# One more feature looked up by matmul, four gathers fewer, and other waits and queues in a recommendation tower

**Profiler page.** How to read it: one execution, slowest core, us unless ns; L and a number is a source line. 1 busy time by engine, 2 the same in 40 slices (tenths; PEclk the granted TensorE clock), 3 DMA queues, 4 the chain that set the end, 5 groups by cost and what they waited for, 6 DMA issues and landing times.

```text
span 106.1 us, 2514 instructions
## 1 busy us (share of the span) xinstructions
PE 97.7 (92%) x980; PEld 81.9 (77%) x980; DVE 73.2 (69%) x161; ACT 62.0 (58%) x146; POOL 63.4 (60%) x69
## 2 busy tenths in 40 slices
PE   5999989399999999999999889979999989998982
PEld 2358868178888888888888889979899979997970
DVE  3099999994699899999991799970523913298210
ACT  4177466961787787795606789922570943196221
POOL 5278777777777777777877777777777700000000
PEclk9999999967999999999999999999999999999999
DMA  2998689987646897999311122222211200000000
GB/s 39 263 358 316 212 213 294 314 263 278 234 169 137 295 260 137 277 398 327 100 49 49 54 54 56 59 60 54 56 49 49 56 25 0 9 0 0 6 0 1
DMA packets 6494, 14.78 MB, mean 139 GB/s; under 512 B 1681, under 2 KB 2193, under 8 KB 6482
## 3 DMA queue, kind: packets, MB, share of 16 engines
q1 hardware_dynamic: 4418, 10.62, 31.8%
q0 software_dynamic: 1920, 3.94, 12.6%
q10 hardware_dynamic: 144, 0.05, 0.4%
HBM read 14.61 MB, written 0.00 MB: 138 GB/s over the span
## 4 chain that ended last, share of the span: by engine, by line
PE 66%; DMA 9%; POOL 8%; DVE 7%; issue 4%; ACT 4%; DVEq 0%
PE gram_ps L562 12%; PE gram_ps L525 10%; PE gram_ps L530 9%; POOL emb L385 8%; PE mlp_ps L591 8%; DVE z_sb L268 6%; PE mlp_ps L525 6%; PE mlp_ps L530 6%; PE turn_ps L543 5%; DMA emb<-in_tbl_dram,ids_sb 5%; PE mlp_ps L631 4%; DMA ids_sb<-in_ids_dram 3%; PE mlp_ps L567 3%; PE mlp_ps L639 2%; ACT z_sb L268 2%
## 5 line engine op out<-in xcount | busy, mean ns | idle before, releaser
L385 POOL DMA_INDIRECT emb<-in_tbl_dram,ids_sb x60 | 61.9, 1032 | 20.5 <-issue 18.0
L485 DVE TENSOR_SCALAR hot<-ids_bc,row_f 125x1024 fp32r<-125x1024 int32 x43 | 30.2, 761 | 3.0 <-PE gram_ps L530 2.4
L268 DVE COPY z_sb<-gram_ps 32x128 f32<-32x128 f32 (+1 forms) x64 | 17.0, 266 | 11.5 <-PE gram_ps L562 10.6
L268 ACT COPY z_sb<-gram_ps 32x128 f32<-32x128 f32 (+1 forms) x64 | 15.7, 245 | 8.3 <-PE gram_ps L562 7.6
L525 PE MATMUL gram_ps<-hot,upper_sb 125*128 125x512 f32 x64 | 18.1, 430 | 0.0
L562 PE MATMUL gram_ps<-embT 128*64 128x56 f32 x512 | 16.2, 223 | 1.0 <-DVE z_sb L268 0.6
L562 PEld LDWEIGHTS gram_ps<-embT 128*64 128x64 f32 x512 | 15.5, 138 | 1.9 <-issue 1.2
L530 PE MATMUL gram_ps<-hot,lower_sb 125*128 125x512 f32 x64 | 16.0, 392 | 0.0
L525 PEld LDWEIGHTS gram_ps<-hot,upper_sb 125*128 125x128 f32 x64 | 12.5, 202 | 2.6
L530 PEld LDWEIGHTS gram_ps<-hot,lower_sb 125*128 125x128 f32 x64 | 12.3, 192 | 2.7
L490 DVE TENSOR_TENSOR lower_sb<-tbl_sb,upper_sb 125x1024 fp32r<-125x1024 f32 (+2 forms) x13 | 13.7, 1067 | 0.2 <-ACT upper_sb L414 0.2
(11 more groups left out here) (50 smaller groups left out, 76.0 us busy)
## 6 DMA issues: line engine op xcount, KB each, us to landing
tbl_sb<-in_hot_tables_dram SPq DMA_DIRECT2D x9, 512.0 KB, 5.8
ids_bc<-in_ids_t_dram SPq DMA_DIRECT2D x11, 256.0 KB, 4.7
emb<-in_tbl_dram,ids_sb POOLq DMA_INDIRECT x60, 4.2
w1p_sb<-in_w_pairs_dram SPq DMA_DIRECT2D x1, 768.0 KB, 7.5
tbl_sb<-in_hot_tables_dram SPq DMA_DIRECT2D x1, 640.0 KB, 6.9
tbl_sb<-in_hot_tables_dram SPq DMA_DIRECT2D x2, 256.0 KB, 4.6
w_sb<-in_W_top_dram SPq DMA_DIRECT2D x1, 512.0 KB, 10.3
bot_sb<-in_bottom_t_dram SPq DMA_DIRECT2D x1, 256.0 KB, 6.9
```

The lines of the kernel that those rows point to most:

```text
L268: last = copy(dst.rearrange("p w b (k q) -> p w b k q", k=2), own)
L385: pool.indirect_dma_start(emb[:, t % 2, s, :], None, tbls[f], bass.IndirectOffsetOnAxis(ids_sb[:, t, f:f + 1], 0))\
L485: nc.vector.tensor_scalar(hot[0:OP, b, r:r + 2, :], ids_bc[0:OP, a, :, :], rows[0:OP, r:r + 1], None, ALU.is_equal).then_inc(hot_ready, 2)
```

**Timings so far.**

| | before |
|---|---|
| median of three runs | 108.28 us (107.54 to 109.66) |
| profiled execution, its own time | 107.97 us |
| span of the profiled execution | 106.1 us |
| PE busy | 97.7 us (92%) |
| VectorE (DVE) busy | 73.2 us (69%) |
| ScalarE (ACT) busy | 62.0 us (58%) |
| GpSimd (POOL) busy | 63.4 us (60%) |
| mean granted PE clock | 0.984 of full speed |

**Task.**

```python
e = jnp.stack([tbl_0[ids[:, 0]], ..., tbl_25[ids[:, 25]]], axis=1)        # (512, 26, 128)
all_emb = jnp.concatenate([r_bottom_output[:, None, :], e], axis=1)       # (512, 27, 128)
gram = jnp.einsum('bfd,bgd->bfg', all_emb, all_emb)
z = gram[:, _TRIU_I, _TRIU_J]                                             # 351 pairs
h = jnp.concatenate([z, r_bottom_output], axis=1)
h = jnp.maximum(h @ W_top1 + b_top1, 0.0)                                 # 512
h = jnp.maximum(h @ W_top2 + b_top2, 0.0)                                 # 256
return h @ W_top3
```

**Change tried.** Feature 25, with a table of 1250 rows, is looked up instead of gathered, as the twelfth lookup; 56 gathers are left, 14 a tile. GpSimd waits for lookup n before gather 4 + 3n (5 + 3n before), for the last two before gathers 39 and 43, and then for half grams 1 to 4 and the first two half layers. The load of `ids_sb`, which the gathers read, goes from ScalarE's queue to the head of SyncE's; the first broadcast of ids goes the other way. From the third lookup on the broadcast goes to 125 partitions instead of 128.

```diff
-ONEHOT = [1, 2, 3, 5, 7, 16, 18, 19, 20, 22, 24]
+ONEHOT = [1, 2, 3, 5, 7, 16, 18, 19, 20, 22, 24, 25]
-ORS = [8] * 10 + [10]
+ORS = [8] * 10 + [10] * 2
-PACE_HOT = {5 + 3 * n: n for n in range(1, NO + 1)}
-PACE_GRAM = {45: 1, 48: 3, 51: 4, 57: 5}
+PACE = {4 + 3 * n: ("hot", n) for n in range(1, NO - 1)}
+PACE.update({39: ("hot", NO - 1), 43: ("hot", NO), 46: ("gram", 1), 47: ("gram", 2), 49: ("gram", 3), 51: ("gram", 4),
+             53: ("l1", 1), 55: ("l1", 2)})
...
-                sp.dma_start(ids_bc[:, a, 0, :], ids_t[i:i + 1, :].to_broadcast([P, B])).then_inc(idbc_in[a], 16)
+
+                n = P if i < 2 else OP
+                if i > 0:
+                    sp.dma_start(ids_bc[0:n, a, 0, :], ids_t[i:i + 1, :].to_broadcast([n, B])).then_inc(idbc_in[a], 16)
...
+            sp.dma_start(ids_sb[:], ids.rearrange("(p t) f -> p t f", p=P)).then_inc(ids_in, 16)
             load_table(0)
...
-                        if t * NG + s in PACE_HOT:
-                            pool.wait_ge(hot_done, PACE_HOT[t * NG + s])
-                        if t * NG + s in PACE_GRAM:
-                            pool.wait_ge(gram_done, PACE_GRAM[t * NG + s])
+                        if t * NG + s in PACE:
+                            stage, n_done = PACE[t * NG + s]
+                            pool.wait_ge({"hot": hot_done, "gram": gram_done, "l1": l1_done, "l2": l2_done}[stage],
+                                         n_done)
...
         def _(act):
-            act.dma_start(ids_sb[:], ids.rearrange("(p t) f -> p t f", p=P)).then_inc(ids_in, 16)
+            act.dma_start(ids_bc[:, 0, 0, :], ids_t[0:1, :].to_broadcast([P, B])).then_inc(idbc_in[0], 16)
```

**After the run.** New time over old: 1.081, so slower.

The kernel became slower: 116.89 us (median, 115.84 to 118.61) against 107.95 us for the kernel before, a ratio of 1.081 (95% interval 1.077 to 1.086). Both medians are of ten runs; the 108.28 us that the forecast starts from is the median of three. Executions more than 1.5% above the fastest of their kernel are left out of the ratio, and the profiled one, 118.45 us, is among them: its loss against the profiled execution before is 10.5 us, where the medians differ by 8.9.

What follows compares the result with a forecast made beforehand. The prediction took the matrix engine, PE, to bound the kernel. It summed 108.28 + 4.1 (lookup less transposes) - 0.5 (moved loads, narrower broadcasts) to about 111.8 us, between 108.8 and 113.3.

Steps and rivals of the forecast that it cites:

- half a microsecond in favour: DMA engines during the early stall: moved id loads and narrower broadcasts change what shares them, direction unreadable from the profile; counted as -0.5 us.
- the forecast's first sentence: Whole kernel: PE bounds it, busy for 92% of the span, with the chain of waits along it from 21.33 us.
- a lookup of ten rows at 4.57 us: PE's chain: two passes, 2.30 + 2.27 us, are added and four transposes, 0.44 us, removed, so 4.1 us more.
- PE waits for gathers only at the start: First tile, second batch: two waits, 2.2 us in all, which the change does not remove; four gathers fewer gain nothing.
- The strongest way to the other side: Early stall: eighth gather lands two microseconds sooner, stall and slow clock go, kernel ends about 109.0 us; within 2%: 0.28.
- As forecast for the waits: GpSimd's new waits hold it to PE's pace; last gather's tile is needed near 90 us or later, so no end effect.

**Why the prediction was wrong.**

The kernel went from 107.95 to 116.89 us. The forecast was slower, 111.8 us (its terms, 108.28 + 4.1 - 0.5, add up to 111.9), between 108.8 and 113.3; the direction was right and the size was not.

**The step that failed.** The forecast saw that the ids are broadcast to 125 partitions instead of 128 from the third lookup on, said that it could not read from the profile which way this and the moved loads would act, and counted half a microsecond in favour for them together, with no row behind that size. The narrower broadcast is the main cause of the loss. With the broadcasts put back to 128 partitions and all else as changed, the kernel took 110.47 us, 2.7% over the kernel before where the whole change is 8.1% over; so this one number costs 5.4 of the 8.1 per cent, 5.8 us of 107.95. Put into the old kernel alone, it took that from 107.6 to 111.24 us. With it fell the forecast's first sentence, that PE bounds the kernel: in the changed kernel PE has 32% of the chain of waits and DMA 35%, where PE had 66% and DMA 9%.

**How 125 rows cost so much.** The broadcast lands about 10 us after its issue (10.35, 9.28 and 11.50 us on the chain of waits of a profiled execution of 118.45 us; 7.88, 9.35 and 10.06 in the old kernel with 125 partitions alone, in an execution of 111.30 us), where one to 128 partitions lands in 4.8 us, and the table that follows it on the queue lands after 11.1 us instead of 5.9. There are three buffers for the broadcast ids. The broadcast, ScalarE's step on it, VectorE's compares and the lower part of the table form a loop, since the lower part must be made before a buffer is filled again, and one turn of this loop carries three lookups. With 4.8 us to land and some 4.7 us for the rest, a turn could take 9.5 us, 3.2 us a lookup, less than PE's 3.7 us and its transposes; PE sets the pace. With 10.35 us a turn took 15.0 us, 5.0 us a lookup, and the loop sets it. The 3.6 us in the old kernel and the 5.8 us in the changed one fit this: where the loop sets the pace, the twelfth lookup costs some 5.0 us and not the 2.9 us that it cost at 128 partitions, 2.1 us more, which is an estimate that no run tests by itself. The profile before had the numbers for this loop; what it could not give was the landing time of a shape that it didn't contain.

**Why 125 and not 126.** With 126 partitions, one row and 2 KB more, the kernel took 111.53 us, and ScalarE waited 4.2 us for the broadcasts instead of 20.5. So the cost is not that of a count below 128 or off a multiple of 16. Against 128 partitions each broadcast to 126 comes with 2 packets under 512 B fewer and each to 125 with 11 fewer (1649, 1629 and 1539 in all, over ten broadcasts). The Trainium skill, "DMA: Bandwidth & Descriptors", section "Why a DMA increments its semaphore by 16 and not by 1", states a rule by which a transfer runs on the largest number of engines, at most 16, that divides the slowest dimension (of those longer than 1) of its source and of its destination. Worked out from that rule, 128 partitions use 16 engines, 126 use 14 and 125 use 5. The packet counts agree with it: 2 and 11 are the engines that 126 and 125 partitions leave out, if each engine that takes part adds one small packet, which the counts fit but no run shows by itself. The times with 128, 126 and 125 (110.47, 111.53 and 116.89 us) agree with it too. That the broadcast lands late because by this rule five engines carry 25 rows each, where sixteen carry eight, is the likely reason and was not measured engine by engine.

**The lookup's price.** The forecast put a lookup of ten rows at 4.57 us, less 0.44 us of transposes, 4.1 us more on the path. The two passes of the twelfth lookup were measured at 2.27 and 2.28 us, so that part was right; the net price was not. The twelfth lookup alone, with old queues, old waits and broadcasts to 128 partitions, took the old kernel from 107.95 to 110.49 us, 2.5 us more (ratio 1.021, interval 1.012 to 1.030); the changed kernel with broadcasts at 128 was 2.9 us over the kernel before.

**Gathers at the end gain nothing.** This step failed too, and it is what makes the price too high: the forecast said that PE waits for gathers only at the start, so that four gathers fewer give nothing back. (It put both waits in front of the second batch of the first tile; 0.38 of the 2.2 us stood in front of the first.) In that profiled execution the granted clock was 0.50, the lower level of 1.2 GHz, from 22 to 24 us after a stall of 1.87 us, and 0.83 as a mean from 20 to 30 us, and PE was late afterwards. In a second profile of the same kernel, at the full clock, PE stood still for another 1.60 us for a batch of gathers, at 46.87 us, and the first gram began at the same time as before, 56.64 against 56.73 us. In the old kernel with the twelfth lookup alone, so with one gather fewer in each tile, this wait is gone, and PE waits for gathers once, early, for 1.7 us; 4.1 less 1.6 us is the 2.5 us that was measured.

**The slow clock gives back its time.** The strongest way to the other side was that the early stall and the slower matmuls after it would go and return 3.4 us. The slower matmuls went, the stall stayed in part (0.78 us in the changed kernel, 1.31 with broadcasts at 128, 1.87 before), and the 1.6 us that the slow matmuls had cost were no gain: in the one profile of the kernel before at the full clock, PE loses them at the next gathers.

**Queues and waits of GpSimd.** The changed kernel with broadcasts at 128 and the old kernel with the lookup alone, which differ in just these, took 110.47 and 110.49 us. As forecast for the waits, no effect on the end is seen; queues and waits were not tried apart.

**What to carry to other kernels.**

Cutting a transfer down to the rows that are needed can cost more than the bytes that it saves: with 2% fewer bytes the landing time doubled, and with one row more nearly all of the loss was gone. So a new count of partitions is an unmeasured shape and is tried by itself. For a ring of buffers, work out (landing + work) / buffers and compare it with the time of a stage on the bounding engine; that tells at which landing time the ring takes over. And before a wait is called the only one, take a second profile: what one execution hides behind a slow stretch, another waits for.

**What the runs showed of the hardware.**

A broadcast of 250 KB to 125 partitions landed in 9.3 to 11.5 us on the chain, one of 256 KB to 128 partitions in 4.8 us in the median, in the same kernel with only that count changed and from the same queue. Each broadcast to 125 partitions came with 11 packets under 512 B fewer than one to 128, each to 126 with 2 fewer. The granted clock of one stretch of 10 us was 0.83 in one execution of the kernel before and 1.00 in another, and the two times were 107.97 and 107.85 us.
